# Norm of the first layer by token halves, gates' projection inside the first turn, second modulation inside the first FFN

### Which function is being tuned?

```python
mod = silu(c) @ wmod                       # six vectors: sa, ca, ga, sb, cb, gb; c is 4 x 256, wmod 256 x 1536
h = layernorm(x) * (1 + ca) + sa
x = x + ga * attention0(h)
h = layernorm(x) * (1 + cb) + sb
x = x + gb * ffn0(h)                       # gate, up, down with weights taken from a table of 16 values
# the second layer has its own c, wmod, attention and a mixture of experts

def attention0(x):                         # 16 heads of 128
    q, k, v, z = silu(x @ Wq), silu(x @ Wk), silu(x @ Wv), x @ Wz
    a, b = x @ Wa, x @ Wb                  # 16 columns each: the gates' projection
    q, k, v = causal convolution over 4 tokens, then rotary q and k, then unit length
    for s in range(4):                     # lags
        gate = sigmoid(lag(a, s) * b)
        out += (sum(q * lag(k, s)) * scale * gate) * lag(v, s)
    return (out * rms * norm_w * silu(z)) @ Wout
```

### Which lines change?

The first norm is computed by halves of 512 tokens, with the loads of x, of the constants and of the first modulation's weights split and put in another order. Of the first modulation only the shift and scale of the first norm (SA, CA) are made ahead of the variance; the other four vectors follow behind the spread. The gates' projection (`project_ba`) and turning (`turn_ba`) go into the first turn, with ScalarE's and VectorE's work on the gates, and SyncE waits for the gates there. The second layer's modulation, with the load of its weights, goes into the first FFN. Other edits rename semaphores and pass a bank number to the helpers of the halves. Cut to its core:

```diff
-        wmod = [G[:, 0:KC * 6 * D], G[:, KC * 6 * D:2 * KC * 6 * D]]
-        ba_sb = G[0:2 * H, 2 * KC * 6 * D:2 * KC * 6 * D + T + PAD]
+        wmod = [G[:, 0:KC * 6 * D], G[:, 4 * T:4 * T + KC * 6 * D]]
+        ba_sb = G[0:2 * H, 6 * T:7 * T + PAD]
+        n0_c, n0_sq, n0_d = [kr, sqk], [sqq, ze], [v_tok, A]
...
+            sp.dma_start(by_part(x_t)[:, :, 0:512], by_part(a["x"])[:, :, 0:512]).then_inc(sg("in_x"), 16)
+            sp.dma_start(cst[:, 0:C_STRICT], a["cst"][:, 0:C_STRICT]).then_inc(sg("in_cst"), 16)
+            sp.dma_start(by_part(x_t)[:, :, 512:T], by_part(a["x"])[:, :, 512:T]).then_inc(sg("in_x1"), 16)
             sp.dma_start(ct[0], a["c0"]).then_inc(sg("in_c"), 16)
             sp.dma_start(ct[1], a["c1"]).then_inc(sg("in_c"), 16)
-            sp.dma_start(x_t, a["x"]).then_inc(sg("in_x"), 16)
-            sp.dma_start(cst, a["cst"]).then_inc(sg("in_cst"), 16)
-            sp.dma_start(wmod[0], a["wmod0"]).then_inc(sg("in_wmod0"), 16)
-            sp.dma_start(wmod[1], a["wmod1"]).then_inc(sg("in_wmod1"), 16)
+            sp.dma_start(by_part(wmod[0])[:, :, 0:M2], by_part(a["wmod0"])[:, :, 0:M2]).then_inc(sg("in_wmod0"), 16)
+            sp.dma_start(wh[0], a["w_qkvz"][0][:, 0:QKV]).then_inc(sg("a0_w0"), 16)
             sp.dma_start(par_in, a["par_in"]).then_inc(sg("in_par"), 16)
-            sp.dma_start(lut, a["lut"].broadcast_to([P, LUT])).then_inc(sg("in_idx"), 16)
-            for par in range(2):
-                sp.dma_start(wh[par], a["w_qkvz"][par][:, 0:QKV]).then_inc(sg(f"a0_w{par}"), 16)
+            sp.dma_start(by_part(wmod[0])[:, :, M2:6 * D], by_part(a["wmod0"])[:, :, M2:6 * D]).then_inc(sg("in_wmod0b"), 16)
+            sp.dma_start(cst[:, C_STRICT:C_ALL], a["cst"][:, C_STRICT:C_ALL]).then_inc(sg("in_cst2"), 16)
+            sp.dma_start(wh[1], a["w_qkvz"][1][:, 0:QKV]).then_inc(sg("a0_w1"), 16)
...
+            sp.dma_start(lut, a["lut"].broadcast_to([P, LUT])).then_inc(sg("in_idx"), 16)
...
             sp.wait_ge(sg("sq_nil"), 48)
-            sp.wait_ge(sg("a_sb"), 5)
+            sp.wait_ge(sg("a_sb"), 6)
             scatter(0, 0)
...
             sp.wait_ge(sg("attn_out"), 2 * KC)
+            sp.dma_start(wmod[1], a["wmod1"]).then_inc(again("in_wmod1")[0], 16)
             sp.dma_start(wo_c, a["wo_codes"]).then_inc(sg("in_wo"), 16)
...
-            mean_pe(pe, "n0")
-            modulation(0)
-            var_pe(pe, "n0")
-            spread_pe(pe, "n0", ln_b)
-            modulation(1)
+            part_mean_pe(pe, "n0a", 0, 4)
+            pe.wait_ge(sg("in_x1"), 16)
+            part_mean_pe(pe, "n0b", 1, 6)
+            pe.wait_ge(sg("silu_c"), 2)
+            pe.wait_ge(sg("in_wmod0"), 16)
+            modulation(0, 3, (SA, CA))
+            part_var_pe(pe, "n0a", n0_sq[0], 5)
+            part_var_pe(pe, "n0b", n0_sq[1], 7)
+            part_spread_pe(pe, "n0a", n0_d[0], 4)
+            part_spread_pe(pe, "n0b", n0_d[1], 6)
+            pe.wait_ge(sg("in_wmod0b"), 16)
+            modulation(0, 2, (GA, SB_, CB, GB))
...
-            pe.wait_ge(*norm("n0", "out"))
-            pe.wait_ge(sg("in_par"), 16)
-            for n in range(2):
-                for k in range(KC):
-                    i = nc.tensor.matmul(bank(4 + n)[0:2 * H, :], par_in[:, M_WBA + k * 2 * H:M_WBA + (k + 1) * 2 * H],
-                                         h_t[:, k * T + n * 512:k * T + n * 512 + 512], start=(k == 0), stop=(k == KC - 1))
-            i.then_inc(sg("ba_ps"), 1)
...
+            def project_ba():
+                pe.wait_ge(*norm("n0b", "out"))
+                pe.wait_ge(sg("in_par"), 16)
                 for n in range(2):
+                    for k in range(KC):
+                        i = nc.tensor.matmul(bank(4 + n)[0:2 * H, :], par_in[:, M_WBA + k * 2 * H:M_WBA + (k + 1) * 2 * H],
+                                             half(h_t, k, n), start=(k == 0), stop=(k == KC - 1))
+                i.then_inc(sg("ba_ps"), 1)
...
+                    if not since(h, 1):
+                        pe.wait_ge(sg("in_lo"), KC * (n + 1))
                     i = halves0(slot(0), par, 0, n)
...
+                    if is_last(h, 0):
+                        pe.wait_ge(sg("mod"), 3)
                     project0(slot(1), 1, 0)
                     if since(h, 2):
                         pe.wait_ge(sg("a0_on"), h - 1)
                     project0(slot(1), 1, 1).then_inc(sg("a0_k"), 1)
+                    if is_last(h, 0):
+                        project_ba()
...
                     i.then_inc(sg("a0_v"), 1)
+                    if is_last(h, 0):
+                        turn_ba()
...
             gate_up(0, 4)
             gate_up(0, 5)
+            pe.wait_ge(*again("in_wmod1"))
+            pe.wait_ge(*norm("n1b", "stat"))
+            modulation(1, 5, range(6))
             part_spread_pe(pe, "n1b", fb)
             pe.wait_ge(sg("lut_done"), LCH)
             down(0)
...
-            square_act(act, "n0", ln_c, ("n0", "centred"))
+            part_square_act(act, "n0a", n0_c[0], n0_sq[0])
+            part_square_act(act, "n0b", n0_c[1], n0_sq[1])
...
+                if is_last(h, 0):
+                    copy_ba()
...
+                    if is_last(h, 0):
+                        tanh_gates()
...
-            for k in range(KC):
-                act.wait_ge(*norm("n0", "out", k))
-                nc.scalar.activation(chunk(hh_h, k), chunk(h_t, k), ACT.Copy).then_inc(sg("in_hi"), 1)
             upper0(0, 0, 0)
+            for n in range(2):
+                for k in range(KC):
+                    act.wait_ge(*norm(("n0a", "n0b")[n], "out", k))
+                    nc.scalar.activation(half(hh_h, k, n), half(h_t, k, n), ACT.Copy).then_inc(sg("in_hi"), 1)
             act.wait_ge(sg("pool_set"), 2)
...
-            centre_dve(dve, "n0")
-            modulation(0)
-            stat_dve(dve, "n0", 1e-5)
-            diag_dve(dve, "n0")
-
-            modulate_dve(dve, "n0", 0, SA, CA)
-            modulation(1)
...
+            part_centre_dve(dve, "n0a", 0, n0_c[0], 4)
+            dve.wait_ge(sg("in_x1"), 16)
+            part_centre_dve(dve, "n0b", 1, n0_c[1], 6)
+            modulation(0, 3, (SA, CA), 1, 0)
+            part_stat_dve(dve, "n0a", 0, 5)
+            part_diag_dve(dve, "n0a", 0, n0_d[0])
+            part_stat_dve(dve, "n0b", 1, 7)
+            part_diag_dve(dve, "n0b", 1, n0_d[1])
             lower0(0, 0)
+            part_modulate_dve(dve, "n0a", 0, 0, n0_c[0], SA, CA, 4)
+            part_modulate_dve(dve, "n0b", 1, 0, n0_c[1], SA, CA, 6)
+            lower_n0(0)
+            lower_n0(1)
+            modulation(0, 2, (GA, SB_, CB, GB), 2, 2)
+            dve.wait_ge(sg("in_cst2"), 16)
+            nc.vector.tensor_scalar(cos_t, cos_t, -1.0, None, ALU.mult).then_inc(sg("a_sb"), 1)
+            dve.wait_ge(sg("a_sb"), 1)
+            dve.wait_ge(sg("in_par"), 16)
...
+                if is_last(h, 0):
+                    gates_by_lag()
                 if 1 in st:
                     conv(2, "v", cv[par])
+                if is_last(h, 0):
+                    gates_scaled()
...
             part_modulate_dve(dve, "n1b", 1, 0, fc, SB_, CB)
+            modulation(1, 5, range(6), 3, 6)
             ffn_half(0)
...
-            rstd_pool(pool, "n0")
-            pool.wait_ge(*norm("n0", "out"))
             for s in "qkv":
                 nc.gpsimd.memset(by_batch(u[s])[:, :, 0:PAD], 0.0)
             nc.gpsimd.memset(qr[:, T:T + TAPS], 0.0).then_inc(sg("pool_set"), 1)
+            pool.wait_ge(sg("pool_set"), 1)
+            part_rstd_pool(pool, "n0a", 0)
+            part_rstd_pool(pool, "n0b", 1)
 
```

More of the change, by code:

```diff
@@ L79, in norm @@
     def norm(tag, step, k=KC - 1):
-        order = [t for t in ("n0", "r0", "n1a", "n1b", "n2a", "n2b", "n3a", "n4a", "n3b", "n4b")
+        order = [t for t in ("n0a", "n0b", "r0", "n1a", "n1b", "n2a", "n2b", "n3a", "n4a", "n3b", "n4b")
                  if t not in {"mean": "r0 n4a n4b", "centred": "r0 n4a n4b", "scaled": "r0 n4a n4b", "out": "r0 n4a n4b", "sq": "r0",
-                              "var": "r0", "rows": "r0", "rows_sb": "r0", "std": "n0 r0 n1a n1b n2a n2b"}.get(step, "").split()]
+                              "var": "r0", "std": "n0a n0b r0 n1a n1b n2a n2b"}.get(step, "").split()]
         if step in ("centred", "sq", "scaled", "out"):
@@ L256, in build @@
         block = ctx.enter_context(nc.Block())
-        def mean_pe(pe, tag, changed=None):
-            for k in range(KC):
-                if changed is not None:
-                    pe.wait_ge(sg("x_new"), KC * changed + k + 1)
-                for n in range(2):
[L266 to L274, removed]
-            for k in range(KC):
[L276 to L283, removed]
         def spread_pe(pe, tag, d):
@@ L289, in spread_pe @@
             i.then_inc(norm(tag, "spread")[0], 1)
[L291 to L311, removed]
         def rstd_pool(pool, tag):
@@ L315, in rstd_pool, with part_mean_pe, part_var_pe @@
```

(157 more changed lines are left out.)

58 lines of the change are left out of this document (16 added, 42 removed).

### Where does the old version spend its time?

The page is one execution under the profiler, slowest core; times in us unless marked ns, Lnnn a source line. Parts: engine busy times, 40 slices in busy tenths (PEclk is TensorE's granted clock), DMA queues, the critical chain, the costliest instruction groups (busy, mean ns, idle before and its releaser), DMA issues.

```text
span 1117.6 us, 16900 instructions
## 1 busy us (share of the span) xinstructions
PE 1023.2 (92%) x5769; PEld 812.0 (73%) x5769; DVE 748.4 (67%) x1295; ACT 553.5 (50%) x1093; POOL 286.9 (26%) x245
## 2 busy tenths in 40 slices
PE   5789999999999999998979999999997996579977
PEld 4568988998998874443459898898995454368866
DVE  1378999899899877984358878778775144423444
ACT  1156877877877778760135555556552023123220
POOL 0004334324433420121021221221200005536660
PEclk9589999999999999999989999999998998689996
DMA  8038678777778772060011111101002002178845
GB/s 275 1 86 162 155 170 166 158 176 160 164 164 190 151 212 66 1 178 1 1 47 39 57 32 52 56 28 56 28 0 72 0 1 85 71 225 271 276 129 190
DMA packets 77517, 121.59 MB, mean 109 GB/s; under 512 B 25043, under 2 KB 54430, under 8 KB 76576
## 3 DMA queue, kind: packets, MB, share of 16 engines
q1 hardware_dynamic: 65440, 86.91, 25.8%
q0 software_dynamic: 12032, 34.11, 15.7%
HBM read 70.31 MB, written 38.08 MB: 97 GB/s over the span
## 4 chain that ended last, share of the span: by engine, by line
PE 78%; DVE 10%; ACT 3%; DMA 3%; issue 3%; POOL 2%; POOLq 0%; SPq 0%; ACTq 0%; DVEq 0%
PE psum L670 9%; PE psum L672 9%; PE psum L671 9%; PE psum L891 5%; PE psum L728 5%; PE psum L1074 5%; PE psum L1033 5%; PE psum L841 3%; PE psum L916 3%; PE psum L800 3%; PE psum L781 2%; PE psum L1084 2%; PE psum L717 2%; PE psum L850 2%; DVE arena L1500 2%
## 5 line engine op out<-in xcount | busy, mean ns | idle before, releaser
L1500 DVE SCALAR_TENSOR_TENSOR arena<-arena,par_in 128x1024 f32<-128x1024 f32 x144 | 183.4, 1283 | 35.6 <-ACT arena L1151 25.9
L670 PE MATMUL psum<-G_r,arena_r 128*128 128x512 f32 x320 | 132.6, 414 | 11.5 <-DVE arena_r L1451 6.9
L671 PE MATMUL psum<-G_r,arena_r 128*128 128x512 f32 x320 | 127.7, 399 | 0.0
L672 PE MATMUL psum<-G_r,arena_r 128*128 128x512 f32 x320 | 127.7, 399 | 0.0
L1929 POOL DMA_DIRECT2D arena<-arena x64 | 53.8, 983 | 214.5 <-DVE arena L1512 214.3
L1294 ACT ACTIVATE arena<-psum,small 128x256 f32<-128x256 f32 x128 | 59.4, 473 | 86.9 <-DVE small L1655 86.8
L1141 ACT ACTIVATE arena<-psum 128x1024 f32<-128x1024 f32 x48 | 49.3, 1027 | 65.9 <-PE psum L672 65.6
L670 PE MATMUL psum<-arena_r 128*128 128x256 f32 x256 | 77.8, 304 | 2.2 <-DVE arena_r L1680 1.5
L670 PEld LDWEIGHTS psum<-G_r,arena_r 128*128 128x128 f32 x320 | 61.4, 192 | 24.9 <-DVE G_r L1446 7.0
L1945 POOL TENSOR_TENSOR arena_r<-arena,arena_r 128x512 fp32r<-128x512 f32 x16 | 20.7, 1294 | 214.2 <-ACT arena_r L1263 214.2
L1978 POOL DMA_INDIRECT out_rows<-arena x64 | 62.9, 983 | 46.7 <-DVE arena L1830 24.6
(11 more groups left out here) (249 smaller groups left out, 2387.2 us busy)
## 6 DMA issues: line engine op xcount, KB each, us to landing
arena<-arena POOLq DMA_DIRECT2D x64, 256.0 KB, 5.6
arena<-in_w_moe SPq DMA_DIRECT2D x33, 384.0 KB, 3.8
slot_rows<-nowhere SPq DMA_DIRECT2D x16, 576.0 KB, 4.4
arena<-slot_rows SPq DMA_DIRECT2D x32, 288.0 KB, 3.8
arena<-bands SPq DMA_DIRECT2D x16, 528.0 KB, 4.1
sq_rows<-arena POOLq DMA_DIRECT2D x16, 512.0 KB, 7.5
arena<-in_w_qkvz SPq DMA_DIRECT2D x16, 384.0 KB, 3.7
arena<-in_qkv_codes SPq DMA_DIRECT2D x16, 384.0 KB, 3.2
```

Of the source, the lines that this page charges most:

```text
L670: nc.tensor.matmul(dst, w_l, x_h, start=start, stop=False, skip_group_check=True)
L671: nc.tensor.matmul(dst, w_h, x_l, start=False, stop=False, skip_group_check=True)
L672: return nc.tensor.matmul(dst, w_h, x_h, start=False, stop=stop, skip_group_check=True)
L1500: nc.vector.scalar_tensor_tensor(by_batch(dst), by_batch(u[s])[:, :, j:j + S], par_in[:, bass.ds(M_CW + (w * H + h) * TAPS + j, 1)], by_ba ...
```

### How long did it take before?

| What | Value |
|---|---|
| time, median of 3 | 1121.56 us |
| profiled execution: time, span | 1119.4 us, 1117.6 us |
| mean granted TensorE clock | 0.947 |
| PE busy | 1023.2 us (92%) |
| DVE busy | 748.4 us (67%) |
| ACT busy | 553.5 us (50%) |
| POOL busy | 286.9 us (26%) |

### Faster or slower?

The kernel now needs 2.4% less time.

The changed kernel takes 1093.62 us (median of 4 runs, 1091.51 to 1096.4); the kernel before took 1120.96 us beside it (4 runs, 1114.7 to 1121.78). The ratio is 0.976, 95% interval 0.9726 to 0.9794: 27 us or 2.4% faster. The profiled execution took 1096.4 us with a span of 1094.6 us, at a mean granted clock of 0.962.

What follows compares the result with a forecast made beforehand. The prediction took a serial start before TensorE's first projection product (58.42 us) as the bound. Removing 31 to 32 us and giving back 7 to 8 left net 24 us: 1121.6 - 24 = 1097 us, range 1087 to 1107.

Steps and rivals of the forecast that it cites:

- The means start at about 5 instead of 8.3 us, 3 us: Start of the first norm: smaller first loads let the means start at about 5 instead of 8.3 us, 3 us gained.
- The second modulation, 10.03 us: Serial start: removing the second layer's modulation, on TensorE at the low clock, takes 10.03 us off.
- the halves, 6 us: First norm: two thirds of the first modulation slide behind the spread and halves pipeline the variance chain, 6 us, an estimate.
- the sum of 31 to 32 us: Serial start: all removed pieces together, 31 to 32 us, putting the first product near 27 us.
- 12 to 13 us of that stretch: Before the first product: of 16.8 us for gates and splitting, 12 to 13 go; splitting stays, by halves and overlapped.
- 3 us for VectorE's work on the gates: First turn: VectorE takes over the gates' lag work, giving back about 3 us.
- half of a ScalarE stall of 4 to 6 us: Head 2's weights load behind the gates' scatter: ScalarE stalls 4 to 6 us once, half of that reaching TensorE.
- TensorE's own 5.8 us on the gates: First turn: TensorE takes 6.2 us of projection (less at full clock) and 2.7 of turning, mostly into gaps.
- In the first FFN 5.25 us in a hole of 3.69, 1.6 us: First FFN: the modulation takes 5.25 us at the full clock in a 3.69 us hole, costing about 1.6 us more.
- The rival, a load put behind in every one of the 16 turns: Turns: the late scatter delays weight loads 1.5 us in each; time stays at 1121 us; chance of within 1% 0.07.

### Why was the prediction right, and where its terms were off?

The prediction was 1097 us in a range of 1087 to 1107; measured were 1093.62 us. Its reason was that the start is one serial chain in front of a TensorE that is then always busy, so that a start moved forward reaches the end nearly whole. That is what the traces show: the first product of the projections moved from 58.42 to 27.78 us (26.59 in a second profile of the same kernel), and of these 30.6 to 31.8 us, 21.7 to 24.1 are left behind the first FFN.

**The main cause** is the first norm by halves with its order on TensorE. With the other two parts alone (the gates in the turn, the second modulation in the FFN) and the norm whole, the first product came at 44.89 us and the kernel took 0.9904 of the time before (0.9869 to 0.9938), where the full change takes 0.976; behind the FFN it was 15.5 to 17.9 us behind the full change. The rows say how. With the norm whole, 48 modulation instructions (7.49 us), the variance of all tokens (6.28) and the spread (3.79) stand one behind the other; with halves it is 16 instructions (1.68 us), half the variance (1.90), and the second half's steps run under the first's. A part of those 15.5 to 17.9 us, 4.2 at the most, is the low clock that this one profile had on the same instructions as the kernel before (7.49 + 6.28 + 3.79 against 5.25 + 5.28 + 2.84), so at least 11 us are left. The other two parts were worth 5.5 to 7.8 us (the gates) and 1.6 to 4.0 (the second modulation) behind the FFN. The prediction had it the other way round, with 22 to 23 of its 31 to 32 us for those two. The halves and the order of TensorE's work were not tried apart, so how they share the gain is open.

**"The means start at about 5 instead of 8.3 us, 3 us"**: the products of the norm's mean started at 6.36 us, 2.1 earlier than before, and no worth of it was seen at the end. With the loads whole and in the old order the first product came 2.3 us later, and the kernel took 1095.83 us beside the 1095.67 of the change on the same chip.

**"The second modulation, 10.03 us" and "the halves, 6 us"**: the sum of 31 to 32 us was right and two of its terms were not; their errors cancelled, which was luck. The modulation was counted with its full place on the chain, but beside it VectorE scaled and shifted h until 36.56 us, so that without the modulation the chain would have gone over VectorE and been shorter by an estimated 5.1 us (41.62 less 36.56), not by 10.03. Put back into the changed kernel, it delayed the first product by 6.8 to 8.0 us and the norm behind the FFN by 1.6 to 4.0. The split norm, counted at 9 us with its loads, was worth 17 at the first product (44.89 less 27.78), some 4 of them the low clock above. What each part is worth beside the others adds up to more than the 30.64 us of all three (17.1, 12.3 and 6.8), as they stand partly beside each other.

**"12 to 13 us of that stretch", the 16.8 us of the gates and the splits**: right. With the gates put back ahead of the turns, the first product came at 40.11 us, 12.3 to 13.5 later. But 5.9 to 7.0 us of it come back in the turns, so that their move is worth 5.5 to 7.8 us behind the FFN.

**Given back in the first turns: 3 us for VectorE's work on the gates, and half of a ScalarE stall of 4 to 6 us**, so 5 to 6 us. Given back were 5.6 to 6.6, and none of it when the gates stayed ahead. In the first turn it was 2.0 to 2.1 us, VectorE's term, counted at 3. TensorE's own 5.8 us on the gates (3.6 of projection, 2.2 of turning) do not stand on the chain, as forecast in the main. The stall came as forecast too, only longer (8.3 and 7.3 us, not 4 to 6), since SyncE's queue holds the weights of head 2 behind the gates' scatter and band. **The step that did not bear out is that half of the stall is the price.** With that load issued ahead of the gates, the stall was gone and no fall of the time was seen (ratio 0.9795 against 0.976). At the end of the turns that kernel had given back 4.55 us where the change gave back 5.56 and 6.61, a difference inside what two profiles of the change differ by, and TensorE waited 4.0 us for the rotary additions instead of 2.5, whose DMAs took 10.66 us on the chain instead of 7.90. So what the late gates cost beyond VectorE's 2.0 us is that the band's read, the fills of the expert buffers, the weights and the rotary additions meet in one stretch of DMA. That these transfers slow each other is read from their landing times (the additions 9.2 us with the gates late and the load early, 5.6 with the gates ahead), and no run moved the fills alone, so how much each transfer costs stays open. The Trainium skill, DMA: Bandwidth & Descriptors, section "Queues, rings and completion order", states that each DMA engine takes turns between the queues that have work for it, packet by packet; the trace agrees in so far as the additions on GpSimd's queue land later (9.2 us against 5.6) when more is on SyncE's queue (2.08 MB in 13 us against 0.85 MB in 10).

**"In the first FFN 5.25 us in a hole of 3.69, 1.6 us"**: it cost 3.3 in both profiles of the change. The mechanism was right and the size off. The modulation took 6.37 us instead of 5.25, as the granted clock fell within it (1.00 up to 483 us, 0.55 over the last 2.3), which is 2.7 more than the hole. The two groups behind it took 0.6 us more: the low level held 4.7 us there, and 3.4 us in the kernel before, where it followed the empty hole. With the modulation and its load at the start, the FFN lost nothing. The hole itself is VectorE's: its diagonal of 128x512 took 6.56 us while GpSimd multiplied 4096 columns for 8.83, ending 0.55 us behind it; the same operation took 0.68 us elsewhere. In the seven other profiles the two started at other distances and the diagonal took 6.55 to 9.27 us, and each time it ended 0.54 or 0.55 us behind GpSimd's. The Trainium skill, SBUF — State Buffer, section "SBUF: two separate sides", states that VectorE, with two inputs in SBUF against a GpSimd operation that reads SBUF, shares a port pair with it as an exclusive lock that the first holds for its whole instruction; the trace agrees with that, as both read SBUF here and GpSimd was first. The prediction took the hole as fixed. In the changed kernel GpSimd waits 1.35 us for its scales, which SyncE loads behind the modulation's weights, and the diagonal ends at 483.94 us, 5.0 behind the last product and not 3.69; with the modulation and its load at the start that wait was absent. The modulation, until 485.29, covers this.

**The rival, a load put behind in every one of the 16 turns**, did not happen: from head 1 to the last the lead over the kernel before stays between 24.0 and 24.1 us.

The lead behind the FFN in the profiles (21.7 to 24.1 us) is below the 27 us between the medians: the profiled execution of the change was the slowest of its four (1096.4 us), and the kernel before spreads from 1114.7 to 1127.6 us over all runs, wider than that difference.

### What carries over to other kernels?

Count what a removed piece is worth by the next wait behind it, not by its own length: 10.03 us of modulation on the chain were worth 1.6 to 4.0 behind the FFN, and for 2.3 us of earlier loads no worth was seen. Work moved out of a serial start takes its transfers along, so look at what the DMA queues carry where it lands, and expect that taking one wait away shows the next one close behind it. A hole on TensorE that is filled with small products is not free: here the granted clock fell among them (6.37 us instead of 5.25), and behind them it stayed low for 4.7 us, against 3.4 behind the same hole left empty.

### What was not expected of the hardware?

- Identical code gave first products at 27.78 and 26.59 us, and leads of 24.03 and 26.27 us at the end of the turns, in two profiled executions. Of the 1.19 us between the first products, 1.14 lie in the eight products of the norm's mean, 6.56 and 5.42 us.
- The same 48 modulation instructions of 4 columns took 5.25 us (kernel before, at the start), 6.37 (kernel after, in the FFN), 7.49 (with the norm whole, at the start) and 7.62 us (in the FFN, with head 2's weights loaded ahead of the gates). TensorE counts as busy all the while; the granted clock in the stretches is 1.00, 0.84 and 0.68 for the first three. In the last kernel (0.69) this took back in the FFN most of what it had led by in the turns over the first profile of the change: 26.19 against 24.03, then 22.13 against 21.71.
